# Attention groups: paired value rounds, spread projections, one negation per group, later key projection

**Profile.** The page is one execution under the profiler, slowest core; times in us unless marked ns, Lnnn a source line. Parts: engine busy times, 40 slices in busy tenths (PEclk is TensorE's granted clock), DMA queues, the critical chain, the costliest instruction groups (busy, mean ns, idle before and its releaser), DMA issues.

```text
span 1398.7 us, 18807 instructions
## 1 busy us (share of the span) xinstructions
PE 1357.2 (97%) x6368; PEld 902.3 (65%) x6368; DVE 791.0 (57%) x1243; ACT 583.6 (42%) x855; POOL 566.6 (41%) x240
## 2 busy tenths in 40 slices
PE   7999999999999999999999999999999999999988
PEld 5666568655785557755587565866658666686645
DVE  4366644666455665456654566546764567536653
ACT  4344542454325534254343544434443344523442
POOL 4145450445404644046440563316623255324432
PEclk9999999999999999999999999999999999999989
DMA  6555533653347522565236562363634537243440
GB/s 208 117 137 71 140 121 47 99 80 125 106 55 107 92 101 98 72 96 107 81 106 80 79 150 68 93 90 52 150 105 73 80 45 165 90 77 48 65 116 30
DMA packets 68889, 133.66 MB, mean 96 GB/s; under 512 B 10783, under 2 KB 11039, under 8 KB 66480
## 3 DMA queue, kind: packets, MB, share of 16 engines
q1 hardware_dynamic: 68856, 133.24, 46.1%
HBM read 72.34 MB, written 10.54 MB: 59 GB/s over the span
## 4 chain that ended last, share of the span: by engine, by line
PE 77%; DVE 8%; ACT 8%; issue 4%; POOL 2%; DMA 0%; ACTq 0%; SPq 0%; DVEq 0%
PE gb L406 16%; PE gb L407 15%; PE gb L408 15%; PE sc L562 8%; PE pv L617 7%; PE sc L578 6%; DVE mx L1086 6%; ACT probs L780 6%; PE ms L635 3%; PE pv L588 2%; PE sc L406 1%; ACT at_s L792 1%; PE sc L407 1%; PE sc L408 1%; POOL probs L942 1%
## 5 line engine op out<-in xcount | busy, mean ns | idle before, releaser
L942 POOL TENSOR_TENSOR probs<-probs 128x2048 f32<-128x2048 f32 x80 | 367.3, 4600 | 378.3 <-PE pv L617 376.4
L1086 DVE TENSOR_REDUCE mx<-sc 128x2 f32<-128x1024 f32 x256 | 313.4, 1224 | 133.2 <-PE sc L562 130.2
L780 ACT ACTIVATE probs<-sc 128x1024 f32<-128x1024 f32 x256 | 246.6, 1024 | 41.4 <-PE sc L578 41.4
L578 PE MATMUL sc<-qst,kst 101*128 101x512 f32 x512 | 174.7, 436 | 13.2 <-ACT probs L780 7.0
L562 PE MATMUL sc<-kst,qst 97*128 97x512 f32 x512 | 171.4, 416 | 1.2 <-DVE mx L1086 1.1
L578 PEld LDWEIGHTS sc<-qst,kst 101*128 101x128 f32 x512 | 83.2, 191 | 121.7 <-ACT probs L780 102.7
L939 POOL TENSOR_TENSOR q_lo<-q_f,q_hi 128x512 fp32r<-128x512 f32 x24 | 30.8, 1283 | 302.5 <-ACT q_f L734 302.2
L617 PE MATMUL pv<-probs,v_sb 128*32 128x512 f32 x1024 | 137.6, 609 | 2.7 <-ACT probs L780 2.7
L562 PEld LDWEIGHTS sc<-kst,qst 97*128 97x128 f32 x512 | 88.2, 188 | 69.2 <-issue 29.0
L926 POOL TENSOR_TENSOR qst<-raw,kst 128x512 fp32r<-128x512 f32 x32 | 41.7, 1323 | 119.1 <-ACT kst L724 119.1
L749 ACT ACTIVATE vself<-gb 128x512 f32<-128x512 f32 x32 | 19.1, 598 | 164.1 <-PE gb L408 164.1
(11 more groups left out here) (156 smaller groups left out, 2863.9 us busy)
## 6 DMA issues: line engine op xcount, KB each, us to landing
qst<-q_hi SPq DMA_DIRECT2D x64, 256.0 KB
kst<-k_hi SPq DMA_DIRECT2D x64, 256.0 KB
ts_s<-wo_parts SPq DMA_DIRECT2D x16, 1024.0 KB, 5.8
raw<-in_w_blk SPq DMA_DIRECT2D x36, 256.0 KB, 2.6
raw<-in_Tt SPq DMA_DIRECT2D x32, 256.0 KB, 5.4
qst<-q_lo SPq DMA_DIRECT2D x32, 256.0 KB
kst<-k_lo SPq DMA_DIRECT2D x32, 256.0 KB
out_t<-xres SPq DMA_DIRECT2D x32, 256.0 KB, 2.0
```

The lines of the kernel that those rows point to most:

```text
L578: mm = pe.matmul(sc[t % 2][:, j], kst[0:K_ALL, slot, h0 + j, cols(c)], qst[0:K_ALL, slot, h0 + j, :], start=True, stop=True)
L780: act.activation(probs[:, t // 2, 2 * (t % 2):2 * (t % 2) + 2], sc[t % 2][:, :, :], ACT.Exp).then_inc(probs_ready, 1)
L942: pool.tensor_tensor(probs[:, c], probs[:, c], probs[:, other], ALU.add).then_inc(ready, 1)
L1086: dve.tensor_reduce(mx[:, c, h0:h0 + 2], sc[t % 2][:, :, :], AX.X, ALU.max).then_inc(red_ready, 1)
```

**Starting point.**

| what | value |
|---|---|
| median of 3 runs | 1397.86 us |
| profiled execution, its own time | 1400.51 us |
| its span | 1398.7 us |
| granted TensorE clock, mean | 0.994 |
| TensorE busy | 1357.2 us (97%) |
| TensorE weight loads busy | 902.3 us (65%) |
| VectorE busy | 791.0 us (57%) |
| ScalarE busy | 583.6 us (42%) |
| GpSimd busy | 566.6 us (41%) |

**Computes.**

```python
x = x + einsum(T[steps - 1], x)                      # L0
x = x + x @ W1[subject].T + b1[subject]              # L1
# L2: attention; seq1 is x, seq2 is another input
q = (seq2 + b_self) @ Wq + bq;  k = (cat[seq1 + b_prev, seq2 + b_self]) @ Wk + bk;  v = cat[seq1, seq2] @ Wv + bv
score_prev = einsum('bhqd,bhkd->bhqk', q, k[:, :, :512]) * SCALE   # masked by length
score_self = (q * k[:, :, 512:]).sum(-1, keepdims=True) * SCALE
w = softmax(concat([score_prev, score_self], -1))
x = x + (w[..., :-1] @ v[:, :, :512] + w[..., -1:] * v[:, :, 512:]) @ Wo + bo
x = x + x @ W3[cat] + b3[cat]                        # L3
```

**Modification.** TensorE: the value rounds 0 and 1, and 2 and 3, stand next to each other after six and after eight probability tiles; the chunks of projections between the tiles are shared out anew, with four inside the second part. The own scores move from ahead of the second maximum tile to ahead of the last, behind the sums of the group before. VectorE: the negation is done once for a group instead of in every tile. ScalarE and VectorE: the keys of the next group are projected and split after the sixth probability tile, except in group 2 of all batches but the last, where they stay ahead of the first; the normalisation and the attended values of the group before move ahead of the probabilities. GpSimd starts its first addition when the first value round is done, and its second after the third.

```diff
--- before.py
+++ after.py
@@ -221,6 +221,10 @@
                 eng.wait_ge(filled[(g - 1) % 2], count(i, g - 1))
             elif not at_start(i):
                 eng.wait_ge(filled[(G - 1) % 2], count(i - 1, G - 1))
+
+        def keys_early(g, last):
+
+            return g == 2 and not last
 
         def cols(m):
             return slice(P * m, P * m + P)
@@ -656,39 +660,42 @@
 
 
 
-                shares = (((1, 2, 1, 2, 1, 1, 1), 4, 2, 0, 1), ((1, 2, 1, 2, 1, 1, 0), 4, 2, 1, 1),
-                          ((1, 2, 1, 2, 1, 1, 0), 4, 2, 1, 1), ((1, 1, 1, 1, 0, 0, 0), 0, 0, 0, 0)) if last else (
-                          ((1, 2, 1, 2, 1, 1, 1), 5, 2, 1, 0), ((1, 2, 1, 2, 1, 1, 0), 4, 2, 1, 1),
-                          ((1, 2, 1, 1, 1, 2, 0), 4, 2, 1, 4), ((1, 2, 1, 2, 1, 1, 0), 4, 2, 1, 1))
+                usual = ((1, 1, 1, 1, 1, 1, 0), 4, 2, (1, 1, 1, 1))
+                shares = (((1, 2, 1, 1, 1, 1, 0), 4, 2, (1, 1, 1, 0)), usual, usual,
+                          ((1, 1, 1, 1, 0, 0, 0), 0, 0, (0, 0, 0, 0))) if last else (
+                          ((1, 2, 1, 1, 1, 1, 0), 4, 2, (1, 1, 1, 1)), usual,
+                          ((1, 2, 1, 1, 1, 2, 0), 5, 2, (1, 1, 1, 1)), usual)
                 for g in range(G):
-                    between, tail, behind, first, close = shares[g]
+                    between, tail, behind, within = shares[g]
                     max_tile(g, 0)
                     for t in range(1, TILES):
                         beside_next(between[t - 1])
-                        if t == 1:
+                        if t == 3 and g:
+                            begin_sums(g - 1)
+                        if t == TILES - 1:
+                            if g:
+                                sums(g - 1)
                             self_scores(g)
-                            if g:
-                                begin_sums(g - 1)
-                        if t == TILES - 1 and g:
-                            sums(g - 1)
                         max_tile(g, t)
                     beside_next(tail)
                     transpose_rows(g)
                     beside_next(behind)
                     prob_tile(g, 0)
                     prob_tile(g, 1)
-                    beside_next(first)
+                    beside_next(within[0])
                     prob_tile(g, 2)
+                    beside_next(within[1])
                     prob_tile(g, 3)
+                    prob_tile(g, 4)
+                    beside_next(within[2])
+                    prob_tile(g, 5)
                     weigh(g, 0)
-                    prob_tile(g, 4)
-                    prob_tile(g, 5)
                     weigh(g, 1)
                     prob_tile(g, 6)
+                    prob_tile(g, 7)
                     spread_self(g)
-                    prob_tile(g, 7)
+                    beside_next(within[3])
                     weigh(g, 2)
-                    beside_next(close)
                     weigh(g, 3)
 
                 for m in range(2):
@@ -871,19 +878,24 @@
                     elif not last:
                         x_hi_block(i + 1, 2)
                         x1_next_block(i + 1, 0)
-                        x_hi_block(i + 1, 3)
                     if g:
                         reciprocal(i, g - 1)
                     self_weight(i, g)
-                    if g < G - 1:
+                    if g == G - 1 and not last:
+                        x_hi_block(i + 1, 3)
+                    if g:
+                        attended(i, g - 1)
+                    if keys_early(g, last):
                         project_k(i, g + 1)
                     spread_rows(i, g)
                     for t in range(TILES):
                         prob_tile(i, g, t)
-                        if g and t == 1:
-                            attended(i, g - 1)
-                        if g == G - 1 and not last and t in (3, 5):
-                            x1_next_block(i + 1, 1 + t // 4)
+                        if t == 5:
+                            if g < G - 1 and not keys_early(g, last):
+                                project_k(i, g + 1)
+                            if g == G - 1 and not last:
+                                x1_next_block(i + 1, 1)
+                                x1_next_block(i + 1, 2)
                     if g == 2:
                         self_values(i, 3)
                 reciprocal(i, G - 1)
@@ -969,10 +981,12 @@
                 split_q(i, 1)
                 for g in range(G):
                     group = G * i + g
-                    pool.wait_ge(probs_used, C * group + 2)
+                    pool.wait_ge(probs_used, C * group + 1)
+                    pool.wait_ge(probs_ready, TILES * group + 4)
                     add_probs(0, 1, pair_ready)
                     if g < G - 1:
-                        pool.wait_ge(probs_used, C * group + 4)
+                        pool.wait_ge(probs_used, C * group + 3)
+                        pool.wait_ge(probs_ready, TILES * group + 8)
                         add_probs(2, 3, rest_ready)
                         pool.wait_ge(rest_ready, (G - 1) * i + g + 1)
                         pool.wait_ge(pair_ready, group + 1)
@@ -1080,21 +1094,24 @@
             def max_tile(i, g, t):
 
                 group, c, h0 = G * i + g, t // 2, 2 * (t % 2)
-                n = TILES * group + t + 1
-                dve.wait_ge(m_ready, n)
-                wait(dve, negm_ready, n - TILES)
+                dve.wait_ge(m_ready, TILES * group + t + 1)
+                if t == 0:
+                    wait(dve, negm_ready, group)
                 dve.tensor_reduce(mx[:, c, h0:h0 + 2], sc[t % 2][:, :, :], AX.X, ALU.max).then_inc(red_ready, 1)
-                if t == 0:
-                    dve.wait_ge(ss_ready, group + 1)
-                    wait(dve, rowsT_ready, group)
-                dve.wait_ge(red_ready, n)
-                dve.scalar_tensor_tensor(out=negm[:, c, h0:h0 + 2].bitcast(F32R), in0=mx[:, c, h0:h0 + 2], scalar=-1.0,
-                                         in1=nself[:, c, h0:h0 + 2], op0=ALU.mult, op1=ALU.min).then_inc(negm_ready, 1)
+
+            def negative_max(i, g):
+
+                group = G * i + g
+                dve.wait_ge(ss_ready, group + 1)
+                wait(dve, rowsT_ready, group)
+                dve.wait_ge(red_ready, TILES * (group + 1))
+                dve.scalar_tensor_tensor(out=negm.bitcast(F32R), in0=mx[:, :, :], scalar=-1.0, in1=nself,
+                                         op0=ALU.mult, op1=ALU.min).then_inc(negm_ready, 1)
 
             def self_argument(i, g):
 
                 group = G * i + g
-                dve.wait_ge(negm_ready, TILES * (group + 1))
+                dve.wait_ge(negm_ready, group + 1)
                 wait(dve, eself_ready, group)
                 dve.tensor_tensor(arg[:, :, :], negm, nself, ALU.subtract).then_inc(arg_ready, 1)
 
@@ -1170,35 +1187,32 @@
                 for g in range(G):
                     for t in range(TILES):
                         max_tile(i, g, t)
-                        if g == G - 1 and not last and t == 3:
+                        if g == G - 1 and not last and t == 4:
                             sum_x1(i + 1, 0)
+                    negative_max(i, g)
                     self_argument(i, g)
                     split_self(i, g)
+                    if g:
+                        normalise(i, g - 1)
+                    spread_rows(i, g)
+                    if keys_early(g, last):
+                        split_k(i, g + 1)
                     if g == G - 1 and not last:
                         sum_x1(i + 1, 1)
-                    if g == 0:
-                        split_k(i, 1)
-                    spread_rows(i, g)
-                    if 0 < g < G - 1:
-                        split_k(i, g + 1)
+                    if g:
+                        attended_lo(i, g - 1)
                     if at_start(i) and g == 0:
                         for n in range(C):
                             weight_lo(2, at_s, n, raw[:, n])
-                    if g:
-                        normalise(i, g - 1)
                     if g == 2 and not last:
-                        t_block(i + 1, 0)
-                        t_block(i + 1, 1)
+                        for kc in range(C):
+                            t_block(i + 1, kc)
                     if g == G - 1 and not last:
                         sum_x1(i + 1, 2)
-                    if g:
-                        attended_lo(i, g - 1)
-                    if g == 2 and not last:
-                        t_block(i + 1, 2)
-                        t_block(i + 1, 3)
-                    if g == G - 1 and not last:
                         x1_low(i + 1, 0)
                         x1_low(i + 1, 1)
+                    if g < G - 1 and not keys_early(g, last):
+                        split_k(i, g + 1)
                     weigh_self(i, g)
                     if g == G - 1 and not last:
```

**Effect.** Change in run time: +11.1%.

The changed kernel took 1554.21 us (median of 4 runs, 1552.31 to 1555.79) against 1397.26 us for the kernel before in the same comparison: a ratio of 1.111, 95% interval 1.110 to 1.113. It is slower by 157 us; a draw, 1395 us, had been forecast.

A forecast was written before the change was run, and what follows sets the result against it. TensorE was taken to bound the 32 attention groups, with gaps from ScalarE and VectorE. A gain of 58 us, less 11 for GpSimd's additions and 45 for late keys, netted -2 us: likeliest 1395 us, range 1372 to 1420.

The forecast's parts named there:

- GpSimd's additions: GpSimd's three additions, 13.8 us, end 1.4 us after the next group's sums want them, in each batch's last group: 11 us lost.
- A second part of 11.3 us with four chunks in it: Probability part of a group: the new order takes 11.3 us with two chunks more than before, so 1.3 us are gained.
- The keys' wait of 2.8 us: After the first two groups, key copies land near 14.1 us, wanted at 11.3: 2.8 x 16 = 45 us lost.
- What a wait costs: At the next group's maxima, each wait for key copies was counted at its own length, 2.8 us, 16 times.
- The first part: Maxima of each group: the negation leaves each tile, VectorE paces at the 1224 ns reduction alone, 0.5 us gained.
- The gain of 58 us: Probability parts and maxima together gain 1.8 us in each of 32 attention groups: 58 us.
- 1417 us with 3.5 us of waiting each: Slower case: key copies hold TensorE 3.5 us each and a group gains only 1.5 us: -48 + 11 + 56.

**Why the prediction was wrong.**

The main cause of the measured outcome: the keys of the next group are projected only after the sixth probability tile, so their copies between partitions land 4.2 us after TensorE wants them, at 17 group starts, 71.3 us in all; and at each of them TensorE's granted clock is at half for another 3.4 or 6.8 us, of which most lies behind the wait. Put alone into the kernel before, late keys took it from 1397.9 to 1542.2 us, 144 us. Moved four tiles sooner in the changed kernel, they gave 94 us back (1554.2 to 1460.7 us). The second cause is GpSimd's additions, which hold up two operations of VectorE in seven batches: with the own scores put back early as well, which ends that, the kernel took 1401.1 us, as before.

Two steps of the forecast failed: it priced the wait for the keys at its length (45 us, where moving them sooner gave 94 back), and it let VectorE and GpSimd run side by side at no cost (where undoing that gave 60).

Point by point:

- **A second part of 11.3 us with four chunks in it** was right: 11.4 us, with ScalarE's key projection at 6.7 us and the copies issued at 7.4 us into it, as was forecast. In group 1 the part held two chunks more, 1.4 us of work, for 0.1 us of time in three batches, and for 0.5 to 0.9 us in the five where some of it ran at half clock. Group 0 of the fifth batch, the wait behind it left out, went from 27.2 to 25.8 us.
- **The keys' wait of 2.8 us** was the right mechanism with too small a size. The copies were given 6.7 us from the first issue to the landing, by sharing out a stretch of six transfers. They took 8.3 us (656.31 to 664.6), of which 7.0 lie behind the issue of the last. That made 4.2 us and not 2.8, and with 17 such waits and not 16 (the last batch has three) 71 us and not 45.
- **What a wait costs** is the first step that failed. The sum took each wait at its own length. The trace shows that after a wait of 4.3 us the granted clock is 0.50 for 6.2 us, with 15 matmuls where the next stretch of the same length does 31. With late keys alone, 79 us of waiting cost 144 us. The half clock is 18.9 us in all before and 175.2 us after; at half speed, the difference is worth up to 78 us of the 157.
- **GpSimd's additions** are the second step that failed. They were feared for the sums alone, 11 us, and there TensorE never waited for them. They cost elsewhere: two operations of VectorE that stand beside them went from 0.43 and 0.69 to 4.80 and 4.87 us in each of seven batches, and TensorE waited 43.7 us for the own product that comes behind (queries times own keys, from which the own scores are made). The sum treated VectorE and GpSimd as independent. Counted from the first probability tile of group 2, VectorE's blocks began at 2.3 us and the addition at 7.1 before (821.47 and 826.34 against 819.21), and at 3.9 and 6.8 after (724.52 and 727.42 against 720.63). With the early own scores these operations end before the additions start, and with the keys mended too, the time falls from 1460.7 to 1401.1 us.
- **The first part** had 0.5 us of gain for each group. Group 0 went from 14.5 to 12.5 us, with three chunks fewer (2.0 us), so that the gain is about nil there. In group 1 of every batch a new wait took more, 2.1 us in most: moving chunks out of the first part lets the query projection's matmuls end late, and ScalarE, in its fixed order, does it ahead of the own weight. TensorE waits for the own rows 22.4 us in all, 4.6 before. This stayed at 22.2 us with the own scores early, so it is not their doing. That it is the chunks' is read from the traces and was not tested by giving the chunks back.
- **The gain of 58 us** (1.8 us for each of 32 groups) does not show in total either. With the keys sooner and the own scores early, 1401.1 us is level with the kernel before; 22.2 us of waiting for the own rows and 11.1 us for ScalarE's tiles stand against the gain there.

Both failed steps could have been read from the trace of the kernel before. In the last group of its last batch TensorE waits 2.4 us for the own rows, and its granted clock is then 0.50 for 10.2 us (a line of the timeline, then the window; a second wait of 1.2 us lies in it):

```profile
1353.93 0.60 PE L597 MATMUL pv<-cst,rows 128*13 128x128 f32 x4 [2.44 <-DVE rows L1107]
1354.50:1364.70 10.20, 8.70 (x25) 3.73 (x28) 2.90 (x5) 6.49 (x8) 0.00 (x0) 0.50 0.13 49
```

And in seven batches a subtraction of VectorE (`qst<-raw,kst`) that takes 0.69 us elsewhere took 3.7 us beside an addition of GpSimd, though no wait of TensorE came of it, here in the fifth batch:

```profile
857.11 4.59 POOL L942 TENSOR_TENSOR probs<-probs 128x2048 f32<-128x2048 f32 x1 [12.55 <-PE pv L617]
858.54 3.71 DVE L1043 TENSOR_TENSOR qst<-raw,kst 128x512 fp32r<-128x512 f32 x1
```

The strongest way to a slower time that the forecast named, 1417 us with 3.5 us of waiting each, had the right wait in it. The range ended at 1420 because each wait was priced at its length and the collision of VectorE with GpSimd at nothing.

**What to carry to other kernels.**

Price a wait of TensorE of a few microseconds above its length: with the late keys alone, 4.9 us of waiting cost 9.0, and in the changed kernel taking 69 us of such waits away gave 94 back. Look in the trace of before for a wait that is already there, and for what the granted clock does behind it. When a projection is moved later to fill gaps, follow it through every step to its reader, the cast, the issue, the copies' queue and the landing, and compare with the time of the first instruction that wants it. When an engine's work is shifted in time, look at what other engines now run beside it: loads that came 1.6 us later were enough to put two operations of VectorE under an addition of GpSimd that they had just missed.

**What the runs showed of the hardware.**

- **VectorE and GpSimd hold each other up.** While GpSimd added from SBUF to SBUF, a cast and a subtraction of VectorE that have only SBUF operands stood until the addition ended (4.80 and 4.87 us; the additions beside them took 4.9 and 4.7 us). Operations with an operand in PSUM did not: 0.68 us for the own values at 737.41, under the third addition. It goes the other way as well: near the start of the changed kernel a subtraction of GpSimd took 2.57 us and not 1.29, with two of VectorE, 0.67 us each, in the same time. The profile shows it as a long operation and not as idle time. The page "SBUF — State Buffer" of the Trainium skill, section "SBUF: two separate sides", says that VectorE and GpSimd share a pair of ports under an exclusive lock, taken by VectorE for its faster two-port modes and for operations with two SBUF inputs, and that the loser blocks for the whole instruction. The trace agrees for the subtraction, and for the cast if it runs in such a mode, which no row says (it takes 0.43 us where the subtraction of the same size takes 0.69). Once the addition was made to come after the blocks, all of these were at 0.43 and 0.69 us again.
- **TensorE's clock at half speed behind a wait.** After 4.3 us without matmuls the granted clock was 0.50 for 6.2 us. Shorter waits had it too: 6.8 us at each of seven waits of 2.5 to 2.7 us for the sums, with the addition held back. Of the eight waits for the own rows in group 1 (1.7 to 2.1 us), five had 3.4 us at half clock in the changed kernel, and one of eight with the keys mended. The same wait for the keys had 3.4 or 6.8 us at half clock in the changed kernel, and 10.2 or 13.7 with the own scores early and nothing else mended. What decides this is open. Summed over the span: 18.9 us before, 175.2 after, 174.1 with late keys alone, 72.7 with the keys mended, 35.0 with the own scores early as well.
- **Copies from SBUF to SBUF are slow in coming.** The three key copies of 256 KB each had landed 8.3 us after the first was issued, and moving the projection by four tiles was enough to hide all but 2.7 us of their 71 us of waits.
